# Unrolled turns of the second cross attention put back into hardware loops, on all five engines

### What does this kernel compute?

```python
x = x + _L0_xattn_ref(_layernorm(x), ctx_1024, ctx_1024, mask, ...)     # 16 heads of 8
x = x + _L0_attn_ref(_layernorm(x), ...)
x = x + _L0_ffn_ref(_layernorm(x), ...)                                 # 8 experts, top 2
x = x + _L1_xattn_ref(ctx_1024, _layernorm(x), mask_BxS2_bk0, ...)      # the stage of the change
x = x + _L1_attn_ref(_layernorm(x), ...)
x = x + _L1_ffn_ref(_layernorm(x), ...)
```

```python
sim = jnp.einsum('bhqd,bhfd->bhqf', q, k)
sim = jnp.where(full_mask[:, None, None, :], max_neg, sim)
out = jnp.einsum('bhqf,bhfv->bhqv', jax.nn.softmax(sim, axis=-1), v)
return out.transpose(0, 2, 1, 3).reshape(B, Q, HIDDEN) @ Wout + bout
```

### Which lines change?

`unrolled` is deleted and its four callers use `peeled`; the Python loop over the middle turns on SP becomes a hardware loop. Turn 0 and turn 7 stay written out; turns 1 to 6 share one body per engine. What each engine computes, and in which order, stays. All lines of the changed kernel are six lower.

```diff
-def unrolled(turns, body):
-
-    for i in range(turns):
-        body(i, i == 0, i == turns - 1)
...
-                for i in range(1, TURNS - 1):
+                with sp.Fori(1, TURNS - 1) as i:
                     for b in range(EIGHT):
                         rows(i, b)
                         mask(i, b + 2)
...
-                unrolled(TURNS, body)
+                peeled(pool, TURNS, body)
...
-                unrolled(TURNS, body)
+                peeled(pe, TURNS, body)
...
-                unrolled(TURNS, body)
+                peeled(act, TURNS, body)
...
-                unrolled(TURNS, body)
+                peeled(dve, TURNS, body)
```

### Where does the old version spend its time?

One profiled execution on the slowest core, in us unless ns is written; L12 is line 12 of the kernel. 1 busy time (PEld: TensorE's weight loads), 2 busy tenths in 40 slices (PEclk: granted clock), 3 DMA queues, 4 the chain that ended last, 5 costly groups with the idle time before them and its releaser, 6 DMA issues. The chain is left out here.

```text
span 1422.3 us, 40223 instructions
## 1 busy us (share of the span) xinstructions
PE 1212.9 (85%) x14789; PEld 901.4 (63%) x14790; DVE 845.9 (59%) x3051; ACT 729.0 (51%) x1582; POOL 315.9 (22%) x687
## 2 busy tenths in 40 slices
PE   5799999866776899999977999999999996668655
PEld 2577777636654577777746888888888873213333
DVE  3477777657844356655545555555555554563587
ACT  2477777537832345444434655555555555425333
POOL 1122221145400111111102444444444440000000
PEclk8899999989956899999989999999999999778855
DMA  2432333100000523333203554545454440000001
GB/s 77 107 74 73 74 74 74 31 1 1 0 0 5 175 83 86 101 89 89 60 8 110 136 133 120 134 119 134 120 133 120 133 112 1 0 0 1 22 0 30
DMA packets 93270, 100.96 MB, mean 71 GB/s; under 512 B 17240, under 2 KB 82400, under 8 KB 93024
## 3 DMA queue, kind: packets, MB, share of 16 engines
q1 hardware_dynamic: 93152, 99.37, 26.4%
HBM read 87.59 MB, written 11.74 MB: 70 GB/s over the span
## 5 line engine op out<-in xcount | busy, mean ns | idle before, releaser
L1377 POOL TENSOR_TENSOR d_p<-d_p,d_rtotal 128x289 f32<-128x289 f32 x256 | 170.3, 665 | 246.5 <-DVE d_rtotal L1517 246.5
L1511 DVE CUSTOM_DVE_ANT_0 d_p<-bank,d_low 128x289 f32<-128x289 f32 x256 | 112.4, 439 | 180.6 <-PE bank L1406 180.6
L1476 ACT ACTIVATE d_p<-d_p,d_nmax 128x289 f32<-128x289 f32 x256 | 137.6, 538 | 98.8 <-DVE d_nmax L1511 98.7
L1419 PE MATMUL bank<-d_pT,d_xr 32*128 32x128 f32 x5120 | 160.9, 275 | 0.0
L1406 PE MATMUL bank<-x_keyT,d_q 128*128 128x289 f32 x512 | 154.8, 423 | 2.5 <-DVE d_nmax L1511 1.3
L1419 PEld LDWEIGHTS bank<-d_pT,d_xr 32*128 32x128 f32 x5120 | 148.7, 187 | 8.8 <-issue 1.5
L430 ACT ACTIVATE a_p<-a_p,a_nmax 128x257 f32<-128x257 f32 x256 | 109.4, 499 | 75.9 <-DVE a_nmax L463 75.9
L1141 PEld LDWEIGHTS bank<-c_w,c_hs 128*128 128x128 f32 x1024 | 120.9, 194 | 14.8 <-issue 14.8
L1525 DVE STREAM_TRANSPOSE d_pT<-d_p 128x320 f32<-128x320 f32 x256 | 128.5, 502 | 1.1 <-POOL d_p L1377 1.1
L1132 PE MATMUL bank<-yT,c_w 128*128 128x512 f32 x256 | 117.6, 603 | 4.6 <-DMA c_w<-in_L_ffn_w 4.6
L1141 PE MATMUL bank<-c_w,c_hs 128*128 128x128 f32 x1024 | 121.1, 277 | 0.0
(11 more groups left out here) (261 smaller groups left out, 2132.3 us busy)
## 6 DMA issues: line engine op xcount, KB each, us to landing
d_xr<-key_rows SPq DMA_DIRECT2D x256, 160.0 KB, 3.1
d_low<-mask_low SPq DMA_DIRECT2D x64, 144.5 KB, 3.4
a_ctT<-in_ctxT SPq DMA_DIRECT2D x64, 128.5 KB, 2.1
a_low<-mask_low SPq DMA_DIRECT2D x64, 128.5 KB, 3.1
c_ct<-in_ctx SPq DMA_DIRECT2D x64, 128.0 KB, 2.3
key_rows<-c_ct SPq DMA_DIRECT2D x128, 64.0 KB, 2.0
c_w<-in_L_ffn_w SPq DMA_DIRECT2D x8, 514.0 KB, 4.3
xT<-in_xT SPq DMA_DIRECT2D x4, 256.0 KB, 3.6
```

Source lines behind the costliest of these rows:

```text
L1377: nc.gpsimd.tensor_tensor(p, p, rtotal[:, b % 2, g:g + 1].broadcast_to([128, KEYS]), ALU.mult).then_inc(normed, 1)
L1419: ins = nc.tensor.matmul(O[j], xr[rows, b % 2, k, :], pT[rows, b % 2, :, 32 * k:32 * k + 32], start=(k == 0), stop=(k == BLOCKS - 1))
L1476: nc.scalar.activation(p, p, ACT.Exp, bias=nmax[:, b % 2, g:g + 1], scale=-1.0, accum_out=total[:, b % 2, g:g + 1]).then_inc(exp_made, 1)
L1511: nc.vector.tensor_tensor_reduce(P[:, b % 2, g, 0:KEYS], S[u % 2], low[:, b % 4, :], -1.0, 3.4e38, ALU.add, ALU.min, accum_out=nmax[:, b % ...
```

### How fast was the old version?

| | |
|---|---|
| median of 3 runs | 1418.24 us |
| the profiled execution | 1424.09 us, of which its span is 1422.3 us |
| `cross_attention_1`, from its first scores | about 765 to 1180 us |
| PE busy over the span | 85% |
| DVE, ACT, POOL busy over the span | 59%, 51%, 22% |
| TensorE clock granted in the stage | 1.00 of full speed |

### Did it help?

New time over old: 1.0251, so slower.

The changed kernel takes 1452.39 us (median of 4 runs, 1450.19 to 1458.45) against 1416.53 us for the kernel before (4 runs, 1414.39 to 1424.09): a ratio of 1.0251, with a 95% interval of 1.0210 to 1.0293. It is slower by 36 us, about 2.5%.

What follows compares the result with a forecast made beforehand. PE was taken as the bound. The profiled execution plus five fetches minus the wait gain, 1424.09 + 9.3 - 0.6 = 1432.8 us, gave a median forecast of 1427 us (+0.6%); range 1414 to 1455, the forecast's own 1419 to 1436.

Steps and rivals of the forecast that it cites:

- Place and mechanism: PE's jump back in turns 1 to 6: first block no longer held, one fetch at each of five taken branches, 9.3 us.
- The price of a miss: At each PE jump: 2.5 us fetch plus 0.35 branch minus 1.0 lead, 1.85 us exposed, bounds 0.45 to 3.25.
- The lead: PE's sequencer ahead of the array at the jump, hiding part of the wait: 1.0 us, bounds 0.5 to 1.9.
- The terms taken as nothing: Register instructions and jumps of POOL, ACT, SP and DVE, and PE's register instructions inside a turn: 0 us.
- the small gain: DVE's waits come earlier, so PE's wait at the output addition shrinks: 12 x 0.05 = 0.6 us gained.
- A: Rival: PE's store holds eight blocks, code stays resident and the jump is hidden; median 1417.6 us, chance 0.22.
- B: Rival: the store thrashes, all eight blocks missed at PE's block boundaries in turns 2 to 6; 40 us, 1458, chance 0.25.
- C: Rival: register work slows each batch by 0.14 us, as in the first attention; 6.7 us, 1425, chance 0.12.
- D: Rival: a real gain, needing the 6.2 us of waits for the output addition and more; D and the rest 0.03.
- The likeliest outcome: Whole kernel within 1% (about 14 us) of the kernel before: chance 0.60.
- the chance of 0.38 for slower: Slower by over 1%: 0.25 from thrashing, 0.10 from the forecast's upper end, 0.03 from slowed batches together with a fetch.

Runs made afterwards that it cites:

- e1_pe_loop: Against the kernel before, only PE's middle turns made a loop, all other engines left unrolled: 1457.12 us, ratio 1.0269.
- e2_pe_flat: Against the kernel before, middle turns of DVE, ACT, POOL and SP made loops, PE left unrolled: 1419.57 us, ratio 1.0012.
- e3_shift52: Changed kernel with 52 tiny matmuls at the start of PE's program, moving the loop body to touch seven blocks: 1420.85 us, ratio 1.0016.
- e10_shift38: Changed kernel with 38 tiny matmuls ahead of PE's program, body touching eight blocks: 1469.98 us (one run).
- e4_shift28: Changed kernel with 28 tiny matmuls ahead of PE's program, body still touching eight blocks: 1443.62 us, ratio 1.0176.
- e9_shift46: Changed kernel with 46 tiny matmuls ahead of PE's program, body touching seven blocks with the shift: 1429.93 us (one run).
- e7_waits: Kernel before, written out, with one empty VectorE instruction between the wait for the turned P and low block and the score wait: 1417.76 us, ratio 0.9988.
- e8_shift52_waits: The kernel of e3_shift52 with the edit of e7_waits: 1418.56 us, ratio 1.0001 against the kernel before.
- e12_shift39: Changed kernel with 39 tiny matmuls ahead of PE's program, body starting exactly at a block and touching seven: 1420.50 us (one run).

### Why was the prediction right and where it was wrong?

**Place and mechanism: right.** The loss was forecast at five taken branches of PE, one missed block at each, because eight touched blocks and one ahead do not fit. e1_pe_loop and e2_pe_flat put the loss on PE; e3_shift52 takes it away by moving the same body; q8 moves 89 packets (88 in e1_pe_loop) where the jumps miss and 44 where they hit. 44 is the program once: by the count PE's whole program is 44.0 to 44.9 blocks long in these kernels, and 76.5 in the kernel before, whose q8 moved 76. The 45 between, nine for each of five jumps, are a turn's code fetched again: eight blocks and the one ahead. In the changed kernel the target's block comes with the array idle and the others ahead of execution, hidden; in e10_shift38 two of the blocks are waited for.

The prediction weighed here what the Trainium skill says on the page "Runtime: NRT & Kernel Launch", section "Instruction fetch mechanics": PE's instruction memory holds 2048 instructions in blocks of 256, and a taken branch to outside the current window of two pages forces a fetch before execution goes on. The runs agree with the 2048: seven blocks and one ahead are kept, eight are not. They disagree with the window of two pages, since e3_shift52 jumps back over seven blocks in 0.208 us.

**The price of a miss: the term that was too small.** Forecast 1.85 us exposed, with bounds of 0.45 and 3.25; the waits show 20.0 / 5 = 4.0 on the matmuls and 4.2 on their loads, over the upper bound. It was built from the landing times of data loads, 2.5 us. The branch itself took 4.07 to 4.51. At the first jump of the changed kernel the packet that I read as the target's starts 1.04 us after the branch does, and the branch ends 3.29 us after that. The lead that should hide part of it was 0.7 us (the branch starts at 856.41, the means end at 854.62 + 2.51 = 857.13), not 1.0.

**The clock: a term that was missing.** Nothing in the sum said that the array runs at half clock behind a stall. What a jump costs beyond its gap is 12.16 - 6.38 - 4.05 = 1.7 us at the first and 13.25 - 6.38 - 4.19 = 2.7 at the second; at the first jump of e4_shift28, with the clock at 1.00, it is 0.2. With it a missed jump costs 6.5 us, and five of them 32.5 where 9.3 stood in the sum. The distances between the means say the same: over the five jumps they are 12.16, 13.25, 13.13, 12.82 and 12.93 us, together 32.4 more than five times 6.38.

**The time behind the stage: also missing, and open.** The 4.3 us behind the stage were not forecast. The kernels with PE's body in the loop have 254.7 to 256.5 us there (e1_pe_loop and e9_shift46), also those whose jumps hit; before has 251.6, e2_pe_flat 252.5 and e7_waits, with PE's program as before, 253.7. So a part is scatter, and the rest may go with PE's shorter program; each figure is of one execution, and what pays for it wasn't tested. It would account for e3_shift52 not being faster than before although its stage is 1.7 us shorter.

**The terms taken as nothing were right, the small gain too low.** Batches inside a turn take 6.37 us, and DVE's, ACT's and POOL's branches 0.045 to 0.056 us. The gain by DVE's waits was forecast at 0.6 us in all, with 1.2 as the upper bound; 403.7 - 402.0 = 1.7 us is what the stage shows with all jumps hit, and without PE's loop it is 1.3 (e2_pe_flat) and 2.1 (e7_waits). The forecast let only the wait at the output addition shrink; the wait of PE's load for the maximum went too.

**The rivals.** A, the code stays: refuted for this kernel, true in the four others that touch seven blocks (e3_shift52, e8_shift52_waits, e9_shift46, e12_shift39). B, every block missed: refuted, there is one gap a turn and not eight, although its 1458 us is nearer to the result than the forecast's 1427. It was a right number from a wrong mechanism. C, register work slows the batches: refuted by 6.37 us. D, a gain of over 1%: it did not come. The likeliest outcome, within 1%, did not come; the chance of 0.38 for slower did. The result lies above the forecast's own range, 1419 to 1436; it lies inside the whole range, up to 1455, only because that was stretched for B, which did not happen. That the range holds it is luck.

### What carries over to other kernels?

On PE, count the blocks of 256 executed instructions that a loop's body touches, not only its length: seven were kept, eight cost 6.5 us at every taken branch of the changed kernel (by the stage's length 4.4 in e4_shift28 and 9.2 in e10_shift38), and one matmul of four instructions more or less, ahead of the loop, decided between them. A loop of at most 6 x 256 + 1 = 1537 instructions touches no more than seven wherever it lies; a longer one has to be placed, or written out, since PE streamed the straight code without a gap. Nothing was gained by the loops even in the best place. Look at the granted clock behind any stall of PE before pricing the stall: the idle time is only the first part of its cost.

### What did the runs show of the hardware?

- PE kept a loop's code when it touched seven blocks (1740 instructions, no packet on q8 in 257 us) and fetched it again every turn when it touched eight. The real place of the code lay 30 instructions behind the count of the built program in every kernel that shows it. What those 30 instructions are, wasn't settled.
- The missed branch is shorter where its body begins late in a block (3.32 to 3.82 us at 27.71 and 27.87) than elsewhere (4.07 to 5.07 us). In those two runs it also ends late in a block, at 34.51 and 34.66. In the changed kernel the fetch ahead had just begun when the branch came; from 856.3 to 858 us the queue shows both packets:

```profile
q8 instruction: 2, 0.03, 11.9%
```

  They start at 856.40, ahead of the branch at 856.41, and at 857.45. At the first jump of e10_shift38, where no packet had just started, the branch ended 2.34 us after its packet's start and not 3.29. That the first packet holds up the second is a reading of these starts, not tested by itself; and the parts differ from jump to jump, since at the fifth of the changed kernel the second packet starts 1.6 us after the branch and the branch ends 2.5 us behind that.
- At stalls of the array of 3.73 to 4.22 us the granted clock fell to half at every jump of the changed kernel, for 3.4 or 6.8 us. In e4_shift28 it fell at stalls of 3.28, 3.04 and 3.23 us, for 3.4 us, and not at those of 3.18 and 2.98: a stall of 3.04 us lowered it and a longer one did not.
- VectorE's second wait in a row is not free where it stands behind the late one: keeping it ahead by an empty instruction (e7_waits) took the load's wait for the maximum, 9.6 us in six turns, to nothing, and 0.25 us off a turn of 51.72.
